# A mixture-of-experts and attention block: the gates of the four row tiles packed side by side

### What does this kernel compute?

```python
shared = jax.nn.silu(X @ sW1 + sb1) @ sW2 + sb2
logits = jnp.einsum('btd,ed->bte', X, routing_W) + expert_bias
activation = jnp.sqrt(jax.nn.softplus(logits))
top_vals, top_idx = jax.lax.top_k(activation, K)          # K = 2 of E = 8
combine = jnp.sum(jax.nn.one_hot(top_idx, E) * top_vals[..., None], axis=-2)
hdn = jax.nn.silu(jnp.einsum('nd,edh->enh', Xf, rW1) + rb1[:, None, :])
y = jnp.einsum('enh,ehd->end', hdn, rW2) + rb2[:, None, :]
routed = jnp.einsum('ne,end->nd', cf, y)                  # cf = combine, by rows
return shared + routed
```

### Which lines change?

The gates of the four row tiles lie side by side, 32 columns for each tile (CR = 32 instead of 128), so that one transpose of 128x128 gives them all; the gates of tile t are then in partitions 32t to 32t+31 of its result. ScalarE's two copies take 128 columns instead of 512. The four tiles' gates are stored by four DMAs instead of one. The second biases are laid out four times, once for each tile's group of partitions, with zeros elsewhere, and are loaded by 20 small DMAs instead of 5. Each spreading matmul of 512 columns is now four of 128. A wait is written ahead of the step aR for the sequences between the first and the last. The lists of steps are unchanged. Left out of the diff below: the constants that go with the new rows, and the reordering of the second biases, done once (tensor_copy and four scalar_tensor_tensor instead of one).

```diff
     NBLK = L // P
-    CR = P
+    CR = 32
     SCALE = float(DH) ** -0.5
...
         rw = sb("rw", [P, KC, 2 * E], F32R)
-        b2s = sb("b2s", [P, D], F32R)
+        b2s = sb("b2s", [P, NT, D], F32R)
         b1 = sb("b1", [P, NE])
...
         eq = xn_flat[:, NT * E * E:2 * NT * E * E].rearrange("p (t e j) -> p t e j", t=NT, e=E)
-        cfrow = xn_flat[0:E, 2 * NT * E * E:]
+        cfrow = xn_flat[:, 2 * NT * E * E:2 * NT * E * E + P]
         rank, top, cf2 = (sb(n, [P, NT, E]) for n in ("rank", "top", "cf2"))
...
                     sp.wait_ge(w_zero, 1)
-                    for r in (32, 40, 48):
-                        sp.dma_start(b2f[r:r + E, :], rb2).then_inc(w_b2, 16)
-                    for r in (56, 57):
-                        sp.dma_start(b2f[r:r + 1, :], sb2.rearrange("(a d) -> a d", a=1)).then_inc(w_b2, 16)
+                    for r in range(0, P, CR):
+                        for k in range(3):
+                            sp.dma_start(b2f[r + E * k:r + E * k + E, :], rb2).then_inc(w_b2, 16)
+                        for k in range(2):
+                            sp.dma_start(b2f[r + 3 * E + k:r + 3 * E + k + 1, :], sb2.rearrange("(a d) -> a d", a=1)) \
+                                .then_inc(w_b2, 16)
                 elif k == "1s":
...
                     sp.wait_ge(f_cr, ns(s, b) + 1)
-                    sp.dma_start(gates[n % 2], cfrow).then_inc(f_g1, 16)
+                    for t in range(NT):
+                        sp.dma_start(gates[n % 2][:, t * P:(t + 1) * P], cfrow[CR * t:CR * t + E, :]).then_inc(f_g1, 16)
                 elif s[1:3] == "sp":
...
                     if m == 0:
-                        sp.wait_ge(f_g1, 16 * ns(s, b) + 16)
+                        sp.wait_ge(f_g1, NGW * (ns(s, b) + 1))
                     wait(sp, f_a, NE * (n - 1) + m + 6 if m < 4 else NE * n + m - 2)
...
             nc.gpsimd.memset(before[:], 1.0).then_inc(w_const, 1)
-            nc.gpsimd.memset(rowlo[:], 1.0).then_inc(w_const, 1)
+            nc.gpsimd.memset(rowpick[:], 1.0).then_inc(w_const, 1)
+            nc.gpsimd.memset(b2s[:].bitcast(F32), 0.0).then_inc(w_const, 1)
             nc.gpsimd.memset(mhalf[:], -0.5).then_inc(w_const, 1)
...
                     act.wait_ge(f_rstd, 4 * n + 4)
-                    wait(act, f_g1, 16 * ns(s, b))
+                    wait(act, f_g1, NGW * ns(s, b))
                     src = xin[b % NXI] if s[0] == "p" else res(b)
...
                     act.wait_ge(f_ct, n + 1)
-                    wait(act, f_g1, 16 * ns(s, b))
-                    nc.scalar.activation(cfrow, bank(s[0] + "C", b)[0:E, :], ACT.Copy).then_inc(f_cr, 1)
+                    wait(act, f_g1, NGW * ns(s, b))
+                    nc.scalar.activation(cfrow, bank(s[0] + "C", b)[:, 0:P], ACT.Copy).then_inc(f_cr, 1)
                 elif s[1:] == "ct":
...
                     wait(act, f_b2, n)
-                    nc.scalar.activation(cft[:], bank(s[0] + "C", b), ACT.Copy).then_inc(f_cth, 1)
+                    nc.scalar.activation(cft[:], bank(s[0] + "C", b)[:, 0:P], ACT.Copy).then_inc(f_cth, 1)
                 elif s[1:3] == "gh":
...
             dve.wait_ge(w_zero, 2)
-            nc.vector.memset(cfs[:, :, 56:58], 1.0).then_inc(w_zero, 1)
+            nc.vector.memset(cfs[:, :, 3 * E:3 * E + 2], 1.0).then_inc(w_zero, 1)
             dve.wait_ge(w_const, NCONST)
...
                     dve.wait_ge(a_o, 2 * b + h + 1)
+                    if 0 < b < B - 1:
+                        dve.wait_ge(f_res, 2 * nth("q", b - 1) + 2)
                     nc.vector.tensor_tensor(res(b)[:, 2 * h:2 * h + 2, :],
...
-                    nc.vector.tensor_copy(cfs[:, :, 32:32 + E].bitcast(F32R), cfs[:, :, 0:E]).then_inc(f_cf, 1)
-                    nc.vector.tensor_copy(cfs[:, :, 48:48 + E].bitcast(F32R), cfs[:, :, 0:E]).then_inc(f_cf, 1)
+                    nc.vector.tensor_copy(cfs[:, :, 2 * E:3 * E], cfs[:, :, 0:E]).then_inc(f_cf, 1)
+                    nc.vector.tensor_copy(cf2[:].bitcast(F32R), cfs[:, :, 0:E]).then_inc(f_cf, 1)
                     dve.wait_ge(f_cf, NCF * n + 5)
-                    nc.vector.tensor_tensor(cfs[:, :, 40:40 + E], cfs[:, :, 0:E], cfs[:, :, 32:32 + E],
-                                            ALU.subtract).then_inc(f_cf, 1)
+                    nc.vector.tensor_tensor(cfs[:, :, E:2 * E], cfs[:, :, 0:E], cf2[:], ALU.subtract).then_inc(f_cf, 1)
                 elif s[1] == "a":
...
                     tile = take_bank(s, b)
-                    for t in range(NT):
-                        mm = nc.tensor.transpose(tile[:, t * P:(t + 1) * P], cfs[:, t, :], ident[:])
-                    mm.then_inc(f_ct, 1)
+                    nc.tensor.transpose(tile[:, 0:P], cfs[:, :, :].rearrange("p t c -> p (t c)"), ident[:]).then_inc(f_ct, 1)
                 elif s[1] == "B":
...
                         pe.wait_ge(f_gk, E * (s[0] == "q") + m - 1)
-                    nc.tensor.matmul(spread_to(m), sel[:, m:m + 1].to_broadcast([P, P]), cft[:], start=True, stop=True) \
-                        .then_inc(f_gpe, 1)
+                    for t in range(NT):
+                        mm = nc.tensor.matmul(spread_to(m)[:, t * P:(t + 1) * P], sel[:, t, m:m + 1].to_broadcast([P, P]), cft[:],
+                                              start=True, stop=True)
+                    mm.then_inc(f_gpe, 1)
                 elif s[1] == "H":
...
                         if n == 0:
-                            pe.wait_ge(w_prep, 6)
+                            pe.wait_ge(w_prep, 6 + NT)
                         pe.wait_ge(f_cth, n + 1)
                         for t in range(NT):
-                            mm = nc.tensor.matmul(yb[:, t, :], cft[:, t * P:(t + 1) * P], b2s[:],
+                            mm = nc.tensor.matmul(yb[:, t, :], cft[:], b2s[:, t, :],
                                                   start=False, stop=False, skip_group_check=True)
```

More of the change, by code:

```diff
@@ L314, in macaron_block @@
         phalf = sb("phalf", [P, NT, 2])
-        rowlo = sb("rowlo", [P, 2])
+        rowlo, rowpick = sb("rowlo", [P, 2]), sb("rowpick", [P, NT])
         xres = sb("xres", [P, NXI + NX1 + 1, NT, D])
@@ L333, in macaron_block @@
         cfs = sb("cfs", [P, NT, CR])
-        cft = sb("cft", [P, L], F32R)
+        cft = sb("cft", [P, P], F32R)
         gate = sb("gate", [P, 4, L])
-        sel32 = sb("sel32", [P, E])
-        sel = sb("selr", [P, E], F32R)
+        sel32 = sb("sel32", [P, NT, E])
+        sel = sb("selr", [P, NT, E], F32R)
         tt, ag = sb("tt", [P, NTT, L]), sb("ag", [P, NG, L])
@@ L353, in macaron_block @@
         b2f = pr[:, 0, 0:2, :].rearrange("p r k -> p (r k)")
+        b2hi = pr[:, 0, 2:4, :].rearrange("p r k -> p (r k)")
         small = x2.rearrange("p t d -> p (t d)")[0:NE, 0:KC * P + HID]
@@ L395, in macaron_block @@
         NCF = 6
-        NCONST = 19
+        NCONST = 20
         NSTK = 16 * 12
         NQW = 16 * 4
+        NGW = 16 * NT
         passes = [("p", b) for b in range(LEAD)]
@@ L622, in _ @@
             nc.gpsimd.memset(sel32[:], 0.0).then_inc(w_const, 1)
-            made = [9]
+            made = [10]
             pool.wait_ge(w_const, made[0])
@@ L637, in _ @@
             select(before[:], ALU.is_gt, 0.0, 0, [[1, E], [-1, E]], 0)
[L639 to L645, removed]
+            select(rowpick[:], ALU.is_ge, 0.0, -2 * E, [[-CR, NT]], 1)
+            select(rowpick[:], ALU.is_ge, 0.0, 3 * E + 1, [[CR, NT]], -1)
+            select(rowpick[:], ALU.not_equal, 0.0, -3 * E, [[-CR, NT]], 1)
+            select(sel32[:], ALU.not_equal, 1.0, 0, [[-CR, NT], [-1, E]], 1)
+            select(sel32[:], ALU.not_equal, 1.0, -E, [[-CR, NT], [-1, E]], 1)
             pool.dma_start(mask[WIN:2 * WIN, :, :], mask[0:WIN, :, :]).then_inc(w_mask, 16)
@@ L820, in biases @@
                 dve.wait_ge(w_const, NCONST)
-                dve.wait_ge(w_b2, 80)
-                nc.vector.tensor_scalar(rowlo[:, 1:2], rowlo[:, 0:1], -1.0, 1.0, ALU.mult, ALU.add).then_inc(w_prep, 1)
+                dve.wait_ge(w_b2, 16 * 5 * NT)
+                nc.vector.tensor_reduce(rowlo[:, 0:1], rowpick[:], AX_X, ALU.add).then_inc(w_prep, 1)
                 nc.vector.tensor_scalar(b2f, b2f, 2.0, None, ALU.mult).then_inc(w_prep, 1)
                 dve.wait_ge(w_prep, 2)
-                nc.vector.tensor_copy(b2s[:], b2f).then_inc(w_prep, 1)
-                dve.wait_ge(w_prep, 3)
-                nc.vector.tensor_tensor(b2f, b2f, b2s[:].bitcast(F32), ALU.subtract).then_inc(w_prep, 1)
+                nc.vector.tensor_scalar(rowlo[:, 1:2], rowlo[:, 0:1], -1.0, 1.0, ALU.mult, ALU.add).then_inc(w_prep, 1)
+                nc.vector.tensor_copy(b2hi.bitcast(F32R), b2f).then_inc(w_prep, 1)
                 dve.wait_ge(w_prep, 4)
+                nc.vector.tensor_tensor(b2f, b2f, b2hi, ALU.subtract).then_inc(w_prep, 1)
+                dve.wait_ge(w_prep, 5)
                 nc.vector.tensor_scalar(b2f, b2f, rowlo[:, 0:1], None, ALU.mult).then_inc(w_prep, 1)
```

(8 more changed lines are left out.)

### What did one profiled run look like?

One profiled execution on the slowest core, in us unless ns is written; L12 is line 12 of the kernel. 1 busy time (PEld: TensorE's weight loads), 2 busy tenths in 40 slices (PEclk: granted clock), 3 DMA queues, 4 the chain that ended last, 5 costly groups with the idle time before them and its releaser, 6 DMA issues.

```text
span 1534.7 us, 41465 instructions
## 1 busy us (share of the span) xinstructions
PE 1500.8 (98%) x13997; PEld 1355.1 (88%) x13997; DVE 1159.2 (76%) x4773; ACT 1132.0 (74%) x3416; POOL 802.3 (52%) x794
## 2 busy tenths in 40 slices
PE   8999999999999999999999999999999999999898
PEld 7988889888988989899898988989998888988788
DVE  6757877868788786877868788786877778786665
ACT  5468787778777887777778777777877778677764
POOL 4444555546455564645546465554655556454443
PEclk9999999999999999999999999999999999999999
DMA  4175537264363735537273453726436362444410
GB/s 120 32 190 148 151 112 192 84 180 132 98 173 106 193 98 149 144 105 185 92 182 117 131 133 122 188 84 180 130 98 174 109 187 82 141 120 129 128 57 28
DMA packets 264408, 199.66 MB, mean 130 GB/s; under 512 B 150875, under 2 KB 220934, under 8 KB 264198
## 3 DMA queue, kind: packets, MB, share of 16 engines
q1 hardware_dynamic: 263988, 196.94, 45.7%
q0 software_dynamic: 32, 0.07, 0.0%
q10 hardware_dynamic: 178, 0.02, 0.0%
HBM read 141.86 MB, written 42.43 MB: 120 GB/s over the span
## 4 chain that ended last, share of the span: by engine, by line
PE 62%; DVE 14%; SPq 6%; issue 6%; DMA 4%; ACT 4%; POOL 4%; DVEq 0%; POOLq 0%; ACTq 0%
PE gb L1083 8%; PE gb L1085 8%; PE gb L1084 8%; PE yb L1083 6%; PE yb L1085 6%; PE yb L1084 6%; PE ptb L1161 5%; PE sb_ L1152 4%; SPq L594 3%; PE cxb L1180 3%; DMA gate<-gates_pair 2%; POOL gl L687 2%; DVE pr L949 2%; SPq L589 2%; PE gb L1202 2%
## 5 line engine op out<-in xcount | busy, mean ns | idle before, releaser
L687 POOL TENSOR_TENSOR gl<-ag,gh 128x512 fp32r<-128x512 f32 x288 | 387.4, 1350 | 309.8 <-ACT gh L790 305.9
L743 ACT ACTIVATE pr<-pr,mx 128x128 f32<-128x128 f32 x1024 | 397.2, 392 | 37.9 <-DVE mx L949 34.3
L670 POOL TENSOR_TENSOR pr<-pr,rinv 128x512 f32<-128x512 f32 x256 | 277.9, 1092 | 230.5 <-DVE rinv L957 229.1
L1083 PE MATMUL yb<-w2h,gh 128*128 128x256 f32 x1152 | 334.1, 290 | 3.3 <-POOL gl L687 2.8
L1084 PE MATMUL yb<-w2h,gl 128*128 128x256 f32 x1152 | 321.5, 279 | 0.0
L1085 PE MATMUL yb<-w2l,gh 128*128 128x256 f32 x1152 | 321.5, 279 | 0.0
L949 DVE CUSTOM_DVE_ANT_0 pr<-sb_,mask 128x128 f32<-128x128 f32 x1024 | 236.1, 286 | 71.8 <-PE ptb L1161 47.4
L805 ACT ACTIVATE tt<-gb,b1half 128x512 f32<-128x512 f32 x288 | 195.8, 681 | 117.3 <-PE gb L1085 101.2
L1083 PE MATMUL gb<-xh,w1h 128*128 128x512 f32 x576 | 241.4, 419 | 2.7 <-DVE ag L1021 2.5
L790 ACT ACTIVATE gh<-ag 128x512 fp32r<-128x512 f32 x288 | 178.8, 627 | 85.4 <-DVE ag L1027 51.7
L1021 DVE SCALAR_TENSOR_TENSOR ag<-gb,b,gate 128x512 f32<-128x512 f32 x256 | 188.7, 745 | 66.7 <-ACT tt L805 34.5
(11 more groups left out here) (159 smaller groups left out, 2800.3 us busy)
## 6 DMA issues: line engine op xcount, KB each, us to landing
gate<-gates_pair SPq DMA_DIRECT2D x240, 256.0 KB, 3.9
ks<-qk_dram SPq DMA_DIRECT2D x256, 128.0 KB, 2.9
qs<-qk_dram SPq DMA_DIRECT2D x512, 64.0 KB, 2.5
qk_dram<-qkh SPq DMA_DIRECT2D x64, 256.0 KB, 2.5
qk_dram<-qkl SPq DMA_DIRECT2D x64, 256.0 KB, 3.2
vb<-va SPq DMA_DIRECT2D x32, 384.0 KB, 7.5
xres<-L_attn_x_dram SPq DMA_DIRECT2D x16, 512.0 KB, 4.8
out_dram<-axn SPq DMA_DIRECT2D x15, 512.0 KB, 3.2
```

Source lines behind the costliest of these rows:

```text
L670: nc.gpsimd.tensor_tensor(pr[:, k], pr[:, k], rinv[:, k, :].unsqueeze(2).to_broadcast([P, NP, P]), ALU.mult).then_inc(a_pn, 1)
L687: nc.gpsimd.tensor_tensor(gl[:, k, :], ag[:, k, :], gh[:, k, :].bitcast(F32), ALU.subtract).then_inc(f_gl, 1)
L743: nc.scalar.activation(pr[:, k, r, :], pr[:, k, r, :], ACT.Exp, bias=mx[:, k, r:r + 1], scale=-1.0, accum_out=rsum[:, k, r:r + 1]).then_in ...
L1083: nc.tensor.matmul(dst, ah, bh, start=start, stop=False, **kw)
```

### How long did it take before?

| | |
|---|---|
| time, median of 3 runs | 1532.63 us (1532.47 to 1535.62) |
| span of the profiled execution | 1534.7 us |
| TensorE (PE) busy | 1500.8 us, 98% |
| VectorE (DVE) busy | 1159.2 us, 76% |
| ScalarE (ACT) busy | 1132.0 us, 74% |
| GpSimd (POOL) busy | 802.3 us, 52% |
| granted TensorE clock | 9 tenths or more in all 40 slices of the span |

### What happened to the run time?

The edit cost 2.4% of the run time.

The changed kernel takes 1569.55 us (median of four runs, 1566.96 to 1578.67) against 1534.12 us for the kernel before beside it: a ratio of 1.0239, interval 1.0205 to 1.0274, so about 36 us slower.

What follows compares the result with a forecast made beforehand. The prediction took TensorE to bound the kernel almost everywhere (62% of the chain). Its terms, -8.0 - 0.7 + 2 + 0.9 + 2.2, made -3.6 us, giving 1529.0 us, range 1520 to 1538.

Steps and rivals of the forecast that it cites:

- TensorE bounds the kernel: Whole kernel: TensorE holds 62% of the chain of waits that ended last, so the change must pay there.
- 80% of the 10.1 us saved on transposes: Gate transposes, 32 passes: three fewer pieces save 0.32 us a pass; 80% was let reach the end, -8.0 us.
- Shorter copies on ScalarE: ScalarE's two result copies, 512 to 128 columns: 0.3 us saved on 62 copies, 18.6 us, counted at 4% as -0.7 us.
- Three more issues on the sync engine's queue: Gate store: four issues, 1.5 us on 30 passes, 45 us; at 6% of the chain +2.7 us, counted +2.2.
- strongest rival: Late issues reach query/key loads or gate broadcasts every second pass: 22 us lost, 10 gained, near 1541 us; slower had 0.19.
- The clear: Start: a clear of 1,024 columns joins the constants that TensorE and VectorE wait for, +0.9 us.
- Each spread: First and last pass: four matmuls of 128 columns replace one of 512, +0.18 us on 16, +2.9 us, counted +2.

### Why was the prediction wrong?

The forecast was 1529.0 us, 3.6 us faster; the kernel takes 1569.55 us against 1534.12 us, ratio 1.0239.

**The main cause** is two costs, of which the sum had one at 2.2 us and the other not at all. First, where the tiles lie: resized small tiles moved the large ones behind them by 32 or 224 bytes, counted within 512. The kernel before with its tiles merely moved there, and nothing else, took 1553.61 us (ratio 1.0112), and the changed kernel with them moved back took 1555.19 us (1.0120, where the changed kernel and two near copies of it had 1.0206 to 1.0239): 17 us, and 13 to 18 us the other way. Second, the four stores of the gates where there was one: in the kernel before alone they made 1548.34 us (1.0071), and taken out of the changed kernel they left 1558.93 us (1.0149): 11 to 14 us, or 9 us once the tiles were moved back (1.0120 to 1.0059). With both undone the changed kernel took 1544.65 us, 1.0059.

Point by point:

- *TensorE bounds the kernel, so 80% of the 10.1 us saved on transposes reaches the end, -8.0 us.* This step failed. The saving was sized rightly, 0.32 us a pass, but it bought nothing that could be measured: with three idle transposes added again in each pass the changed kernel took 1569.86 us, no more than without. In 12 of the 32 passes a wait stands right behind the transpose, mostly for VectorE's row maxima, and there it grew from 0.73 to 1.06 us, by the 0.33 us saved. In the others TensorE went on at once and lost the saving at some later wait. A share of the chain averages over the whole span and does not say where the next wait is. Whether the saving would count once both costs above are undone was not run.
- *Shorter copies on ScalarE, -0.7 us.* The copy shrank from 0.60 to 0.28 us as estimated, and ScalarE was busy for 12.9 us less (18.6 was the estimate); no gain in the kernel's time is seen.
- *Three more issues on the sync engine's queue, 45 us at 6% of the chain, +2.7 us, of which +2.2 were counted.* The mechanism was right, its price was not: the queue was held for only 1.0 us more a pass (1.50 against 0.49 us), 30 us in all instead of 45, and yet the kernel lost 9 to 14 us. The 6% was no price for more work: the gates came just in time. In the kernel before VectorE waited for them 11 times, 12.0 us in all and 2.1 us at the longest, in the changed one 23 times, 35.8 us in all; with the four stores alone in the kernel before it was 18 times, 28.5 us. The prediction's strongest rival, in which the late issues reach the query and key loads or the gates in every second pass, had this mechanism. Its time of 1541 us was added up wrongly: 22 us lost and 10 gained, from 1532.63, are 1544.6 us; and the 10 were not gained.
- *Nothing was said of TensorE's clock.* Where a wait for gates left TensorE without work for 2.35 us, its granted clock was then 0.50 for 3.4 us, by estimate 1.7 us more. Mean clocks of 0.998 and 0.991 make some 11 us more than before, an estimate; they belong in part to both costs above.
- *Nothing was said of addresses.* The term was put at nothing without a reason, though the change resized six small tiles. In the kernel before with its tiles moved and nothing else changed, the mean distance from a matmul's start to the next went from 122.0 to 123.8 ns for 256 columns and from 239.9 to 241.8 ns for 512, at full clock, which is about 12 us; the lower mean clock makes about 9 more by estimate; and TensorE was idle no longer than before (33.7 against 33.9 us). The DMA engines were busy for 732 us instead of 701 with the same transfers, and the first key loads came 0.26 us later behind the stores of q and k. The page "DMA: Bandwidth & Descriptors" of the Trainium skill, section "How a descriptor splits into AXI transactions", says that a descriptor which does not start at a multiple of 256 bytes begins with a transaction from the boundary below it, whose unused bytes still cost beats. By the count of the tiles q, k and v moved off such a multiple, and the 732 us instead of 701 agree with it, though no run shows how many transfers the rule touches. The matmuls' slower pace is another matter, shown only by these traces. By TensorE's busy and idle time the greater part of the 17 us goes through its own matmuls and its clock; what share of the clock's falls the later DMAs caused, and which step of address matters, was not separated.
- *Start and end.* The clear cost 1.0 us as forecast (0.9). Missed was the preparation of the second biases, 3.09 us in four operations of 32 partitions (one of them took 1.56 us, the others 0.48) against 0.48 us in one; with one operation the first pass was 1.5 us less late, though the whole was not measurably faster. Each spread, one matmul before and four now, cost 0.15 us more (0.39 against 0.24), and the last pass fell back by about 1.3 us. With both main costs undone 9 us are left (ratio 1.0059). In that kernel's trace the first pass is 2.7 us behind the kernel before, the fifth 11.0 us and the end 8.1 us, so most of the rest arises in the second to fifth pass. The store of 128 rows, which holds the queue for 0.57 us instead of 0.30, may be part of it; the cause stays open.

### What carries over to other kernels?

A small tile added, grown or shrunk moves every tile declared after it. Before timing such a change, work out where the large tiles start, and pad them back, or the comparison times two changes at once; here the tiles alone made 17 us. A saving on the busiest engine is worth only as much as the next waits leave of it: look for those on the same engine, not at its share of the chain. And a queue with 6% of the chain may have little slack: look how often, and how long, its product is already waited for.

### What did the runs show of the hardware?

- Moving tiles in SBUF, the memory that the engines and DMAs work in, cost time on two engines at once. Tiles of the first FFN layer's inputs moved by 32 bytes and those of its hidden values and of q, k and v by 224, counted within 512. The distance from one matmul's start to the next at full clock rose from 122.0 to 123.8 ns for 256 columns and from 239.9 to 241.8 ns for 512. A store of q and the load that waits for it lay 4.32 instead of 4.06 us apart, and each DMA engine was busy for 732 instead of 701 us. In all this was 1.1% of the kernel.
- In the changed kernel, TensorE 97% busy, pauses of 2.12, 2.35, 2.34 and 1.70 us were followed by a granted clock of 0.50, three times for 3.4 us and once for 10.2 us. Three other pauses of 1.7 to 2.0 us were not, and the fall at 185.4 us came without idle time in the 3.4 us ahead of it.
- An issue of 4 KB of gates on the sync engine's queue took a median of 0.30 us (up to 1.13), an issue of 64 KB from 128 partitions 0.57 us, and one of a piece of q 0.61 us.
- ScalarE pays for issues too: with the four stores on its queue it stood idle for 23.1 us ahead of the next copies.
